# Local softmax attention run as two parts one block apart, with the normalising on GpSimd

**Trace summary.** One profiled execution on the slowest core, in us unless ns is written; L12 is line 12 of the kernel. 1 busy time (PEld: TensorE's weight loads), 2 busy tenths in 40 slices (PEclk: granted clock), 3 DMA queues, 4 the chain that ended last, 5 costly groups with the idle time before them and its releaser, 6 DMA issues. The chain is left out here.

```text
span 5369.0 us, 99140 instructions
## 1 busy us (share of the span) xinstructions
PE 4867.9 (91%) x24816; PEld 2009.3 (37%) x24816; DVE 4057.0 (76%) x6006; ACT 3487.9 (65%) x4565; POOL 3051.9 (57%) x1898
## 2 busy tenths in 40 slices
PE   6769999999999999999999997688888988888798
PEld 3313333333333333333333332355554445555443
DVE  4758888888888888888888886677774237777523
ACT  3558888888888888888888884344443224444322
POOL 1368898998988988989989894122121002122100
PEclk9879999999999999999999998888888998888899
DMA  3441122022202110220222002200000000000000
GB/s 102 145 73 19 16 29 29 5 29 29 29 6 29 28 22 13 29 29 6 29 29 29 6 6 99 69 3 3 3 3 17 0 21 3 3 3 3 17 0 31
DMA packets 104982, 140.72 MB, mean 26 GB/s; under 512 B 41900, under 2 KB 78336, under 8 KB 98816
## 3 DMA queue, kind: packets, MB, share of 16 engines
q1 hardware_dynamic: 104960, 140.47, 12.8%
HBM read 94.26 MB, written 46.14 MB: 26 GB/s over the span
## 5 line engine op out<-in xcount | busy, mean ns | idle before, releaser
L648 DVE TENSOR_TENSOR wt<-ps_n,y 128x512 f32<-128x512 f32 x4096 | 2565.9, 684 | 366.5 <-PE ps_n L570 362.0
L524 POOL TENSOR_TENSOR y<-y 128x1024 f32<-128x1024 f32 x1408 | 2640.7, 1893 | 326.7 <-ACT y L610 323.9
L610 ACT ACTIVATE y<-ps_d 128x1024 f32<-128x1024 f32 x2048 | 1982.5, 1020 | 385.2 <-DVE wt L648 215.9
L570 PE MATMUL ps_n<-qr,kr 96*128 x4096 | 1420.2, 382 | 4.9
L542 PE MATMUL ps_d<-qf,kf 96*128 (+1 forms) x4104 | 1224.3, 380 | 0.3 <-ACT y L610 0.3
L549 PE MATMUL ps_o<-wt,v_pair 128*32 128x512 f32 x8200 | 1092.9, 605 | 0.8 <-DVE wt L648 0.8
L570 PEld LDWEIGHTS ps_n<-qr,kr 96*128 x4096 | 335.6, 97 | 1188.9 <-issue 947.5
L619 ACT ACTIVATE y<-y 128x1024 f32<-128x1024 f32 x640 | 677.1, 1058 | 8.2
L942 POOL TENSOR_TENSOR wa_u<-wa_u,wa_vs 128x256 f32<-128x256 f32 x66 | 48.2, 731 | 1053.3 <-DVE wa_vs L1110 1053.3
L542 PEld LDWEIGHTS ps_d<-qf,kf 96*128 (+1 forms) x4104 | 399.2, 97 | 460.5 <-issue 30.6
L1070 ACT ACTIVATE wa_pr<-wa_sm,wa_nmx 128x256 f32<-128x256 f32 x512 | 253.8, 497 | 448.7 <-DVE wa_nmx L1146 448.7
(11 more groups left out here) (142 smaller groups left out, 4309.4 us busy)
## 6 DMA issues: line engine op xcount, KB each, us to landing
qk_part<-p SPq DMA_DIRECT2D x24, 1024.0 KB, 4.5
value_groups<-osb SPq DMA_DIRECT2D x512, 32.0 KB, 1.6
og<-value_groups SPq DMA_DIRECT2D x32, 512.0 KB, 7.4
qf<-qk_part SPq DMA_DIRECT2D x96, 128.0 KB, 4.4
kf<-qk_part SPq DMA_DIRECT2D x96, 128.0 KB, 7.7
qr<-qk_part SPq DMA_DIRECT2D x96, 128.0 KB, 10.9
kr<-qk_part SPq DMA_DIRECT2D x96, 128.0 KB, 14.2
w_qkv_l<-in_L_ffn_wqkv SPq DMA_DIRECT2D x3, 1536.0 KB, 6.9
```

What stands on the lines that cost most here:

```text
L524: nc.gpsimd.tensor_tensor(y[:, r], y[:, r], y[:, r], ALU.mult).then_inc(sq_pool, 1)
L570: nc.tensor.matmul(ps_n[:, tile % NRING, :], kr[:, ds(k_at + tile * P, P)], qr[:, ds(q_at, CH)], start=True, stop=True).then_inc(num_done, 1)
L610: nc.scalar.activation(y[:, u % YRING], ps_d[:, u % 2], ACT.Abs_reciprocal_sqrt).then_inc(rsqrt_done, 1)
L648: nc.vector.tensor_tensor(wt[:, tile % WRING, :], ps_n[:, tile % NRING, :], y[:, u % YRING, tile % 2, :], ALU.mult).then_inc(w_ready, 1)
```

**Old kernel.**

- time, median of 3 runs: 5365.74 us (5364.93 to 5366.34)
- profiled execution: 5370.8 us, its span 5369.0 us
- busy over the span: PE 91%, DVE 76%, ACT 65%, POOL 57%
- stretch 4600 to 4700 us, in the second layer's window attention: PE 81.18, DVE 77.52, ACT 44.28, POOL 19.48 us busy of 100
- mean granted TensorE clock, whole span and that stretch: 0.942 and 0.88

**Reference program.**

```python
h = shift_token(x)
q, k, v = jnp.split(h @ wqkv, 3, axis=-1)        # 8 heads of 64
q = l2norm(q) * qs; k = l2norm(k) * ksc
q, k = rotary_xpos(q, k)
bk, bv = (look_around(bk), look_around(bv))      # the block of 128 tokens and the one before it
sim = jnp.einsum('bhwid,bhwjd->bhwij', bq, bk)
sim = jnp.where(mask, -jnp.finfo(sim.dtype).max, sim)
attn = jax.nn.softmax(sim, axis=-1)
out = jnp.einsum('bhwij,bhwjd->bhwid', attn, bv)
x = x + o @ wo
```

**Modification.** One turn of the loop now works on three blocks: `before` (its second half of the heads, from the transposition on, and its output), `x`, and `ahead` (its projections). `vv` gets a ring of four slots, and the loop runs four blocks a turn with the first and the last blocks written out. The multiplication by the reciprocal moves from VectorE to GpSimd (`probs`), the second `maximum` moves behind `normalize`, and the second reciprocal (`invert(before, 1)`) is made one turn later, behind the first mask addition of the next block. GpSimd stages the columns and tables of block x+2 at the end of its turn x, behind `probs(x, 1)`. No block past the last is projected any more.

```diff
...
 NHT = len(HT)
 TAIL_AT = P // 2
+VRING = 4
 FCOLS = 1 + N + P
...
-        vv = sb("vv", [P, 2, INNER])
+        vv = sb("vv", [P, VRING, INNER])
...
+        class At:
+
+            def __init__(self, i, k):
+                self.b, self.k, self.par, self.half, self.slot = i * VRING + k, k, k % 2, i * (VRING // 2) + k // 2, k % VRING
+                self.i = i
+
+            def step(self, d):
+                return At(self.i, self.k + d)
+
+        def blocks(eng, turn):
+
+            turn(At(0, 0), None, At(0, 1))
+            with eng.Fori(0, (NB - VRING) // VRING) as i:
+                for k in range(1, VRING + 1):
+                    x = At(i, k)
+                    turn(x, x.step(-1), x.step(1))
+            for b in range(NB - VRING + 1, NB):
+                x = At(0, b)
+                turn(x, x.step(-1), x.step(1) if b + 1 < NB else None)
...
-            def prepare(b, par, b2):
...
+            def stage(x):
+
+                if not (isinstance(x.b, int) and x.b < 2):
+                    pool.wait_ge(s["projected"], (x.b - 2) * 3 + 3 + ONE)
+                nc.gpsimd.tensor_copy(hst[:, x.par, 0, :], f0[:, 0, ds(x.b * P + 1, P)]).then_inc(s[f"staged{x.par}"], 1)
+                nc.gpsimd.tensor_copy(hst[:, x.par, 1, :], f0[:, 1, ds(x.b * P, P)]).then_inc(s[f"staged{x.par}"], 1)
+
+            def scale(x):
+
+                pool.wait_ge(s[f"tab{x.par}"], x.half * 32 + 32 + ONE)
+                if not (isinstance(x.b, int) and x.b < 2):
+                    pool.wait_ge(s["sind"], (x.b - 2) * KINDS + KINDS + ONE)
                 for tab, out in ((cos, cq), (sin, sn)):
-                    nc.gpsimd.tensor_tensor(out[:, par].rearrange("p k (e d) -> p k e d", e=2), bcast(tab[:, par], 2, 2),
+                    nc.gpsimd.tensor_tensor(out[:, x.par].rearrange("p k (e d) -> p k e d", e=2), bcast(tab[:, x.par], 2, 2),
                                             qk_scale[:].rearrange("p k (e d) -> p k e d", e=2), ALU.mult)\
-                      .then_inc(s[f"scaled{par}"], 1)
-
-                pool.wait_ge(s["sind"], b * KINDS + KINDS + ONE)
+                      .then_inc(s[f"scaled{x.par}"], 1)
+
+            def rotate_k(x):
+
+                pool.wait_ge(s["sind"], x.b * KINDS + KINDS + ONE)
                 nc.gpsimd.tensor_tensor(u[:, 1, :, 0:HALF], u[:, 1, :, 0:HALF], v[:, 1, :, HALF:FD], ALU.subtract).then_inc(s["rot_k"], 1)
                 nc.gpsimd.tensor_tensor(u[:, 1, :, HALF:FD], u[:, 1, :, HALF:FD], v[:, 1, :, 0:HALF], ALU.add).then_inc(s["rot_k"], 1)
 
+            def probs(x, g):
+
+                pool.wait_ge(s["recip"], x.b * 2 + (g + 1) + ONE)
+                nc.gpsimd.tensor_tensor(pr[:, g], pr[:, g], bcast(rden[:, g, :], 2, 2 * P), ALU.mult).then_inc(s["probs"], 1)
+
+            def turn(x, before, ahead):
+                probs(x, 0)
+                if ahead:
+                    rotate_k(ahead)
+                probs(x, 1)
+                if ahead and not (isinstance(x.b, int) and x.b + 2 >= NB):
+                    stage(x.step(2))
+                    scale(x.step(2))
+
             nc.gpsimd.memset(f1[:, :, 0:1], 0.0).then_inc(s["cleared"], 1)
             nc.gpsimd.memset(kT[:, :, 1, :], 0.0).then_inc(s["cleared"], 1)
-            nc.gpsimd.memset(vv[:, 1, :], 0.0).then_inc(s["cleared"], 1)
+            nc.gpsimd.memset(vv[:, VRING - 1, :], 0.0).then_inc(s["cleared"], 1)
             weights.wait_window(pool)
-            prepare(0, 0, 0)
-            with pool.Fori(0, NB // 2) as i:
-                prepare(i * 2 + 1, 1, i)
-                prepare(i * 2 + 2, 0, i + 1)
+            for b in range(2):
+                stage(At(0, b))
+                scale(At(0, b))
+            rotate_k(At(0, 0))
+            blocks(pool, turn)
...
-                    pe.wait_ge(s["squared"], b + ONE)
-                    if not first:
-                        pe.wait_ge(s["f1_ready"], b - 1 + ONE)
+                    pe.wait_ge(s[f"staged{x.par}"], x.half * 2 + 2 + ONE)
+
+                    pe.wait_ge(s["squared"], x.b + ONE)
+                    if not (isinstance(x.b, int) and x.b < 2):
+                        pe.wait_ge(s["f1_ready"], x.b - 2 + ONE)
                 elif n == 2:
-                    pe.wait_ge(s["v_kept"], b + ONE)
+                    pe.wait_ge(s["v_kept"], x.b + ONE)
...
-            def turn_qk(b):
-                pe.wait_ge(s["normed"], b + 1 + ONE)
-                pe.wait_ge(s["p_kept"], b * 2 + ONE)
+            def turn_qk(x):
+                pe.wait_ge(s["normed"], x.b + 1 + ONE)
+
+                if not (isinstance(x.b, int) and x.b == 0):
+                    pe.wait_ge(s["p_kept"], x.b * 2 - 1 + ONE)
...
+            def scores(x, g):
+                pe.wait_ge(s["masked"], x.b * 2 + g + ONE)
...
+            def turn_probs(x, g):
+                pe.wait_ge(s["probs"], x.b * 2 + (g + 1) + ONE)
+                if g == 0 and not (isinstance(x.b, int) and x.b == 0):
+
+                    pe.wait_ge(s["p_kept"], x.b * 2 + ONE)
...
+            def values(x, g):
+                pe.wait_ge(s["p_kept"], x.b * 2 + (g + 1) + ONE)
+                if g == 0:
+                    pe.wait_ge(s["o_kept"], x.b + ONE)
+                for yy in range(PAIRS // 2):
                     for r in range(2):
-                        x = g * (PAIRS // 2) + xx
+                        y = g * (PAIRS // 2) + yy
...
-            def attend(b, par, ahead):
-
-                pe.wait_ge(s["q_kept"], b + 1 + ONE)
-                pe.wait_ge(s["k_kept"], b + 1 + ONE)
-                pe.wait_ge(s["masked"], b * 2 + ONE)
-                scores(b, 0)
-                project(*ahead, 0)
-                pe.wait_ge(s["masked"], b * 2 + 1 + ONE)
-                scores(b, 1)
-                project(*ahead, 1)
-                project(*ahead, 2)
-                turn_probs(b, 0)
-                pe.wait_ge(s["p_kept"], b * 2 + 1 + ONE)
-                turn_probs(b, 1)
-                pe.wait_ge(s["o_kept"], b + ONE)
-                values(b, 0)
-                values(b, 1)
-                turn_qk(ahead[0])
-
-                pe.wait_ge(s["o_kept"], b + 1 + ONE)
-                pe.wait_ge(s["squared"], b + 2 + ONE)
+            def output(x, ahead):
+
+                pe.wait_ge(s["o_kept"], x.b + 1 + ONE)
+                if ahead:
+                    pe.wait_ge(s["squared"], ahead.b + 1 + ONE)
...
+
+            def turn(x, before, ahead):
+
+                pe.wait_ge(s["q_kept"], x.b + 1 + ONE)
+                pe.wait_ge(s["k_kept"], x.b + 1 + ONE)
+                scores(x, 0)
+                if ahead:
+                    project(ahead, 0)
+                scores(x, 1)
+                if ahead:
+                    project(ahead, 1)
+                if before:
+                    turn_probs(before, 1)
+                    values(before, 0)
+                if ahead:
+                    project(ahead, 2)
+                turn_probs(x, 0)
+                if before:
+                    values(before, 1)
+                if ahead:
+                    turn_qk(ahead)
+                if before:
+                    output(before, ahead)
...
+            last = At(0, NB - 1)
+            pe.wait_ge(s["p_kept"], last.b * 2 + 1 + ONE)
+            turn_probs(last, 1)
+            values(last, 0)
+            values(last, 1)
+            pe.wait_ge(s["f1_ready"], last.b + ONE)
+            output(last, None)
...
+            def keep_v(x):
+                act.wait_ge(s["projected"], x.b * 3 + 3 + ONE)
+                nc.scalar.activation(vv[:, x.slot, :], ps_p[:, KINDS, :], ACT.Copy).then_inc(s["v_kept"], 1)
...
+                if g == 0 and not (isinstance(x.b, int) and x.b == 0):
+                    act.wait_ge(s["valued"], x.b * 2 - 1 + ONE)
...
-            def attend(b, par):
-                softmax(b, 0)
-                softmax(b, 1)
-                keep_probs(b, 0)
-                square(b + 1)
-                keep_probs(b, 1)
-                norms(b + 1)
-                act.wait_ge(s["valued"], b * 2 + 2 + ONE)
-                act.wait_ge(s["outp"], b + ONE)
+            def keep_out(x):
+                act.wait_ge(s["valued"], x.b * 2 + 2 + ONE)
+                act.wait_ge(s["outp"], x.b + ONE)
                 nc.scalar.activation(oT[:], ps_o[:], ACT.Copy).then_inc(s["o_kept"], 1)
 
-                keep(b + 1, 1 - par)
+            def turn(x, before, ahead):
+                softmax(x, 0)
+                if before:
+                    keep_probs(before, 1)
+                if ahead:
+                    square(ahead)
+                    norms(ahead)
+                    keep_v(ahead)
+                keep_probs(x, 0)
+                if before:
+                    keep_out(before)
+                if ahead:
+                    keep_q(ahead)
+                softmax(x, 1)
...
-            def probs(b, g):
-                dve.wait_ge(s["exped"], b * FH + HG * (g + 1) + ONE)
+            def invert(x, g):
```

(210 more changed lines are left out.)

10 lines of the change are left out of this document (6 added, 4 removed).

**Estimate beforehand.** TensorE and its waits were taken to set the window attention's pace: 20.4 - 3.6 + 4.5 + 0.3 = 21.6 us a block, 1.2 us longer, 75 us over 64 blocks, giving 5440 us, between 5380 and 5510 us.

**After the run.** Change in run time: +0.46%.

The changed kernel takes 5388.98 us (median of 5 runs, 5388.83 to 5391.16) against 5365.74 us before: 23.2 us more, a ratio of 1.0046 with a 95% interval of 1.0035 to 1.0058 (the two medians alone give 1.0043). It is slower, as forecast, but by a third of the 75 us that were forecast. The profiled execution took 5388.83 us, its span 5387.0 us.

What follows compares the result with a forecast made beforehand.

Steps and rivals of the forecast that it cites:

- The waits ahead of the transpositions of the probabilities, 3.6 us a block, go away.: Window attention: TensorE's idle time before transposing probabilities VectorE still multiplies, 3.6 us of a 20.4 us block, disappears.
- A new wait appears for the staged columns, behind mask addition, reciprocal, multiplication and copies.: Before each next projection, TensorE waits about 4.5 us: 1.22, some 0.2, 1.89 and 2 x 0.49 us, with hand-offs.
- The clock drops again behind the new wait and nothing comes back; 0.3 us more.: Over the projections the clock falls again; nothing gained, perhaps 0.4 us more a block, 0.3 in the sum.
- First and last blocks cancel.: At the loop's ends: the dropped projection past the last block and the added drain about cancel.
- The prediction's strongest way to the other side: Window attention: one wait for two keeps clock high, 1.8 us back, block 19.7 us, kernel 5320 us; faster had chance 0.09.

**Why the kernel got slower, and why by only a third of the forecast.**

The main cause is the place of two small copies. In the changed kernel GpSimd stages the columns of the next projection behind its second multiplication, and TensorE waits 3.85 us for them in every block. With the copies alone put ahead of that multiplication the kernel took 5224.1 us instead of 5389.0, that is 2.7% less than before the change instead of 0.4% more. The change does remove TensorE's waits for the probabilities, 3.64 us a block. It then spends 3.85 us on this one and 0.56 us on another, and gets 0.4 us back from the clock.

Point by point:

- **"The waits ahead of the transpositions of the probabilities, 3.6 us a block, go away."** Right. TensorE's rows showed 94.7 us of them before, in a stretch of 530 us or 26 blocks, and 0.0 after.
- **"A new wait appears for the staged columns, behind mask addition, reciprocal, multiplication and copies."** The wait came, and the timelines show its links end to end. The size was put at 4.5 us and measured 3.85. The copies were priced at 0.49 us each from the kernel before and took 0.29 and 0.30 us here. The 0.2 us allowed for hand-offs were not needed either: the links themselves add up to 1.23 + 0.17 + 1.89 + 0.29 + 0.30 = 3.88 us, and some start before the one ahead of them has ended by the profile.
- **"The clock drops again behind the new wait and nothing comes back; 0.3 us more."** (The text spoke of perhaps 0.4 us, the sum took 0.3.) This step failed. The drop did come: the projection behind the wait takes 3.44 us in the turn shown instead of 1.98. But the forecast charged slow work behind the new wait without taking off what lay behind the two old ones. There the clock had held at 1.00 through the first wait, 1.56 us, and fallen during the second, 1.99 us, so that the second transposition (1.97 us against 1.10) and all the products with v behind it ran slow (3.54 us together, now 1.15 us each half). The kernel before, TensorE's timeline and one stretch with its granted clock, and then the changed kernel's products with v:

```profile
4716.31 1.10 PE L993 MATMUL wa_ps_t<-ident,wa_pr 128*128 128x128 f32 x8 [1.56 <-DVE wa_pr L1152]
4719.39 1.97 PE L993 MATMUL wa_ps_t<-ident,wa_pr 128*128 128x128 f32 x8 [1.99 <-DVE wa_pr L1152]
4721.29 3.54 PE L1003 MATMUL wa_ps_ov<-wa_pT,wa_vv 128*64 128x128 f32 x32
```

```profile
4714.70:4716.30 1.60, 0.05 (x1) 0.00 (x0) 1.56 (x4) 1.39 (x5) 0.00 (x0) 1.00 0.00 0
```

```profile
4706.17 1.15 PE L1053 MATMUL wa_ps_ov<-wa_pT,wa_vv 128*64 128x128 f32 x16
```

  The same matmuls took 16.41 us a block instead of 16.79, and the granted clock rose from 0.86 to 0.91. So the term was -0.4 us, not +0.3.
- **Not in the sum: a second wait.** TensorE now also waits 0.56 us a block for the normalised q and k. With the second maximum put back ahead of the normalising that wait was 2.01 us and the kernel took 5490.1 us. That part of the change is worth 101 us in this order: without it the kernel is 2.3% slower than before the change.
- **"First and last blocks cancel."** Nearly. From the first projection of a layer's window attention to the first matmul of its MLP the traces show 13.2 and 12.7 us more, of which the steady blocks make up some 31 x 0.36 = 11 (20.84 against 20.48 us each). The remaining 2 us a layer are what the first and last blocks add, with a drain in which TensorE waits 2.15 and 2.66 us for GpSimd's multiplications.

The sum by measured terms: 20.5 - 3.7 + 3.85 + 0.56 - 0.4 = 20.8 us a block, against 21.6 forecast. Of the 0.8 us between them the clock's term accounts for 0.7 and the size of the new wait for 0.65, and the second wait, which the forecast left out, made up for 0.56 of this: that the miss is no larger is luck to this extent. The 26 us of the two layers compare with 23.2 us between the medians. The two traces as a whole differ by 18.0 us, because in the trace of the kernel before the stages ahead of the window attention, which the change does not touch, took 8.1 us more.

The last rows of TensorE in the changed kernel's second layer (timeline) show that drain:

```profile
5056.97 1.97 PE L1040 MATMUL wa_ps_t<-ident,wa_pr 128*128 128x128 f32 x8 [2.15 <-POOL wa_pr L974]
...
5066.13 1.06 PE L1040 MATMUL wa_ps_t<-ident,wa_pr 128*128 128x128 f32 x8 [2.66 <-POOL wa_pr L974]
```

The prediction's strongest way to the other side was that one wait in place of two leaves the clock high, for 5320 us. It came about in part only: the clock fell in every turn that the timelines show, but over less work. That is why 0.4 us came back where this rival had put 1.8.

GpSimd's multiplication, slower than VectorE's (1.89 against 1.23 us), is not the cause by itself; it is half of the 3.85 us wait only because the copies stand behind it. With both multiplications back on VectorE the kernel took 5348.5 us, which is 124 us more than with GpSimd multiplying and the copies moved.

What stays open is the lower bound of this order. With the copies moved a block should have taken 15.5 us, by the sum made before that run, and took 18.1, because TensorE then waits 2.33 us for the normalised q and k. The trace puts that down to VectorE being held up by GpSimd (0.80 us for an instruction that takes 0.17 alone, 0.92 us for the scaled tables); no run took these away one at a time. ScalarE is a rival that no run tested: the same transposition also needs its copy of the probabilities, which stands in ScalarE's order behind the norms of the next block and ended within 0.02 us of the normalising.

**What to carry to other kernels.**

When work of one block is spread over two turns, go through each engine's program order for small tasks that now sit behind a task of the later block, and ask who needs them: two copies of 0.3 us behind the wrong multiplication cost 165 us here. Price a wait of TensorE together with the work behind it, by rows at both clock levels: how many waits there are and which matmuls follow them counts as much as their sum. An engine that is not the busiest can still set the pace through the order of its instructions: VectorE was busy for 134.4 of 208.3 us over ten blocks of the changed kernel, and putting one maximum of it back in its old place cost 101 us.

**What the runs showed of the hardware.**

- The cost of a wait of TensorE is not its length alone. When the wait went from 3.85 to 4.67 us, by scaling the tables ahead of the copies, a block became 1.35 us longer, since in every second block the lower clock then also held over the second scores (2.08 us against 1.13 us). The changed kernel around such a drop, by stretch (granted clock in the last column but two):

```profile
4717.50:4718.50 1.00, 0.00 (x0) 0.00 (x0) 0.96 (x2) 0.00 (x0) 1.00 (x1) 1.00 0.00 0
4718.50:4719.50 1.00, 0.00 (x0) 0.00 (x0) 0.52 (x1) 0.45 (x2) 1.00 (x4) 0.79 0.00 0
4719.50:4720.50 1.00, 0.98 (x1) 0.50 (x2) 0.00 (x0) 1.00 (x6) 0.80 (x2) 0.50 0.00 0
...
4722.50:4723.50 1.00, 1.00 (x7) 0.56 (x8) 0.31 (x1) 0.00 (x0) 0.00 (x0) 1.00 0.00 0
```

  TensorE had stopped at 4715.66 us, and its clock went from 2.4 to 1.2 GHz some 3 us later, just ahead of its next work; it rose again after 3 us of that work. The Trainium skill says in "TensorE: Matmul & The Clock Gate", section "What's actually happening", that "the default state is throttled, and activity releases the throttle". By that rule, the trace agrees: the level rose only behind work, not with its start. In another run the fall came later than the stop itself: with the copies moved TensorE stopped for 2.33 us, and its clock stood at 1.00 for 1.2 us of the work behind the stop before it fell.
- A VectorE instruction on 128 x 4 elements takes 0.17 us alone and 0.79 us beside GpSimd's multiplication: it ended at 4719.02 us, with GpSimd's instruction (4718.99 us). The halves of the rotation of q do the same. The first half takes 0.43 us in a layer's first block, where no such multiplication runs. With the copies moved it began 0.76 us before GpSimd's multiplication ended (4709.25 us), took 1.04 us, and ended 0.28 us behind it. With the second maximum put back, it took 1.00 us and again ended 0.28 us behind GpSimd's multiplication. Other instructions were not slowed beside the multiplication: the maximum over 128 x 1024 elements, with one input in SBUF, took its 1.22 us, and the multiplication with the rotary tables, with one input in PSUM, its 0.69 us. The mask addition never ran beside it. The Trainium skill names such a conflict in "GPSIMD Engine Reference", section "8. Key points": GpSimd shares its SBUF interfaces with VectorE, and they contend when VectorE's instruction has two SBUF inputs or runs in a mode that uses both ports. The rotation of q, which has two SBUF inputs, agrees, with 1.04 against 0.43 us. No run here shows which mode the small instruction used.
